# Wider small matmuls, tile constants by DMA, and norms moved at both ends of a fused encoder kernel

## What was changed

- Small matmuls get 128 rows and 128 columns: weights, operands and transposes are padded with zeros (the useful outputs stay the same), and PSUM is written on all partitions.
- Most small jobs lose `all_out`: they wait for their own bank alone. The turns of y in the linear block use four bank halves where there were two.
- The norm of batch 0 is taken by VectorE in the linear layer's block (`first_rows`), with an inverse root by integer shift and three Newton steps on VectorE. Its load in the last block is gone.
- In that block VectorE does the last add of each quarter, which GpSimd did for three of four.
- GpSimd's fills of constants in the last block become 13 DMAs from constant arrays; the fill of `vop` moves to a later step.
- In the last period VectorE takes the two inverse roots itself.

```diff
-        self.fcw = sb("w_fcw", [D + 1, 2, D])
-        self.backm = sb("w_backm", [D, BACKW])
+        self.xn = sb("w_xn", [P, NA, D])
+        self.wall = sb("w_all", [P, 512])
+        self.fcw = sb("w_fcw", [P, 2, P])
+        self.backm = sb("w_backm", [P, BACKW])
...
-                    if g >= 2:
-                        pe.wait_ge(y1_ok, g - 1)
+                    if g >= 4:
+                        pe.wait_ge(y1_ok, g - 3)
...
-                def finish(q):
-                    pool.wait_ge(scaled, q + 1)
-                    pool.tensor_tensor(pair(z, q), pair(sq, q), hrow[:, :, 2 * q:2 * q + 2, :], ALU.add).then_inc(h_ok, 1)
...
+                    ch.wait()
+                    tt(pair(z, q), pair(sq, q), hrow[:, :, 2 * q:2 * q + 2, :], ALU.add).then_inc(h_ok, 1)
+
+                def first_rows():
+
+                    src, sqr = pair(z, 0)[:, :, 0, :], pair(sq, 0)[:, :, 0, :]
+                    v.wait_ge(h_ok, 1)
+                    ch.step(red(xst[:, 0], src, AX.X, ALU.add))
+                    ch.step(ts(xst[:, 1], xst[:, 0], -1.0 / D, None, ALU.mult))
+                    ch.step(tt(w.xn[:], src, bcast(xst[:, 1], D), ALU.add))
+                    ch.step(tt(sqr, w.xn[:], w.xn[:], ALU.mult))
+                    ch.step(red(xst[:, 0], sqr, AX.X, ALU.add))
+                    ch.step(ts(xst[:, 2], xst[:, 0], 1.0 / D, EPS, ALU.mult, ALU.add))
+                    inverse_root(nc, ch, xst[:, 3], xst[:, 2], xst[:, 1])
+                    ch.step(tt(w.xn[:], w.xn[:], bcast(xst[:, 3], D), ALU.mult))
...
                 scale(2)
+                first_rows()
                 scale(3)
...
+                        sp.dma_start(qop[pad].bitcast(F32).rearrange("k n e q -> k (n e q)"), many("c_zeros", pad, NH * NE * LP // 2)).then_inc(late_ok, 16)
+                        sp.dma_start(kop[pad].bitcast(F32).rearrange("k n q -> k (n q)"), many("c_zeros", pad, NH * LP // 2)).then_inc(late_ok, 16)
+                        sp.dma_start(kop[low].bitcast(F32).rearrange("k n q -> k (n q)"), many("c_minus", low, NH * LP // 2)).then_inc(late_ok, 16)
+                        for e in range(NE):
+                            free_ = slice(32 * e + HD, 32 * e + 32)
+                            sp.dma_start(mk[free_].bitcast(F32).rearrange("k n q -> k (n q)"), many("c_pairs", free_, NH * LP // 2)).then_inc(late_ok, 16)
...
-                        mm = pe.transpose(bank()[0:D, (a - c[0]) * P:(a - c[0] + 1) * P], src[:, a, :], ident[:])
+                        m = min(2, NA - a)
+                        mm = pe.transpose(bank()[0:D * m, (a - c[0]) * P:(a - c[0] + 1) * P], src[:, a:a + m, :].rearrange("p a d -> p (a d)"), ident[:])
...
-                        gate(base, True)
+                        gate(base)
                         pe.wait_ge(squared, (p + 1) * 9 + FEATS.index((2, c)) + 1)
-                        mm = pe.matmul(bank()[0:HE, 0:FB], blkkb[:], squares[0:D, slot[2, c], :], start=True, stop=True)
+                        mm = pe.matmul(bank()[:, 0:FB], blkkb[:], squares[0:D, slot[2, c], :], start=True, stop=True)
...
-                        gate(base, True)
+                        gate(base, kind == "fc1" and c == 0)
                         i = int(kind == "fc2")
-                        mm = pe.matmul(bank()[0:D, 0:FB], fcw[:, i, :], (hx1 if i else fxt)[:, c * FB:(c + 1) * FB], start=True, stop=True)
+                        mm = pe.matmul(bank()[:, 0:FB], fcw[:, i, :], (hx1 if i else fxt)[:, c * FB:(c + 1) * FB], start=True, stop=True)
...
-                    if not att and not prev:
-                        pool.wait_ge(rstd, 1)
-                        pool.memset(kop[KT:P].bitcast(F32), 0.0).then_inc(late_ok, 1)
-                        pool.wait_ge(late_ok, 2)
-                        pool.memset(kop[KT:KB_], -1.0).then_inc(late_ok, 1)
-                        pool.wait_ge(late_ok, 3)
-                        pool.memset(mk[:], 1.0).then_inc(late_ok, 1)
...
                         if prev and s == FXNORM[2]:
-                            v.wait_ge(rstd, roots0 + 2)
+                            if att:
+                                v.wait_ge(rstd, roots0 + 2)
+                            else:
+                                v.wait_ge(var, variances(p) + 1)
+                                inverse_root(nc, ch, stat[:, 3], stat[:, 2], stat[:, 1])
```

More of the change, by code:

```diff
@@ L1007, in root @@
                     pool.tensor_tensor(stat[:, 3, c], stat[:, 2, c], mh[:], ALU.pow).then_inc(fr, 1)
-                def finish(q):
-                    pool.wait_ge(scaled, q + 1)
-                    pool.tensor_tensor(pair(z, q), pair(sq, q), hrow[:, :, 2 * q:2 * q + 2, :], ALU.add).then_inc(h_ok, 1)
[L1013 to L1019, removed]
+                for q in range(NQ):
+                    root(q)
             @block.vector
@@ L1817, in norms_before, with variances @@
         def norms_before(p):
-            if isinstance(p, int) and p <= 0:
-                return 1 + p
-            return p * 5 - 2 if isinstance(p, int) and p == B else p * 5 - 1
+            if p <= 0:
+                return 0
+            return p * 5 - 3 if p == B else p * 5 - 2
+        def variances(p):
+            if p <= 0:
+                return 0
+            return p * 3 - 2 if p == B else p * 3 - 1
         def periods(run):
@@ L1840, in _ @@
             def _(sp):
[L1841 removed]
+                for s_, c in ((xn_ok, 2), (exped, 2), (summed, PB), (free, 2), (acc_free, 2), (stored, 16), (spilled, 16), (result, 1)):
                     sp.sem_inc(s_, c)
@@ L1844, in run @@
                     c, d = p + 1, p - 1
-                    if pro:
+                    if pro and att:
                         src = xsrc(c)
@@ L1850, in run @@
                     if not att and not prev:
+                        many = lambda name, r, n: rows(t[name][0:n], r.stop - r.start)
+                        pad, low = slice(KB_, P), slice(KT, KB_)
+                        sp.dma_start(qop[pad].bitcast(F32).rearrange("k n e q -> k (n e q)"), many("c_zeros", pad, NH * NE * LP // 2)).then_inc(late_ok, 16)
[4 more added lines that the diff above has]
+                            sp.dma_start(mk[free_].bitcast(F32).rearrange("k n q -> k (n q)"), many("c_pairs", free_, NH * LP // 2)).then_inc(late_ok, 16)
+                        for x in (fxt, hx1):
+                            sp.dma_start(x[D + 1:P], many("c_zeros", slice(D + 1, P), LP)).then_inc(late_ok, 16)
+                            sp.dma_start(x[D:D + 1], many("c_ones", slice(D, D + 1), LP)).then_inc(late_ok, 16)
+                        sp.dma_start(pm[D:P], many("c_zeros", slice(D, P), LP)).then_inc(late_ok, 16)
+                        sp.dma_start(ot[LAST:P, :, NA - 1, :], many("c_ones", slice(LAST, P), NH * MIXW).rearrange("p (n w) -> p n w", n=NH)).then_inc(late_ok, 16)
                         for n in range(4):
@@ L2343, in run @@
                             put_values(NH - 1)
-                        if pro and s == XNORM[0]:
-                            v.wait_ge(h_load, (p + 2) * 16)
+                        if pro and att and s == XNORM[0]:
+                            v.wait_ge(h_load, (p + 1) * 16)
                             ch.step(red(statx[:, 0, 0:NA], hb[:], AX.X, ALU.add))
@@ L2355, in run @@
                                 put_values(PUT.index(s))
+                            if s == BOUND and not att:
+                                ch.step(nc.vector.memset(vop[:], 0.0))
+                                ch.step(nc.vector.memset(vop[:, :, :, HD:HD + 1], 1.0))
                             if s == FIRST_CHECK + 1 and not att:
@@ L2457, in consts @@
         "c_halves": half,
+        "c_zeros": np.zeros(NH * NE * LP // 2),
+        "c_ones": np.ones(LP),
+        "c_minus": np.full(NH * LP // 2, np.uint32(0xBF80BF80)).view(np.float32),
+        "c_pairs": np.full(NH * LP // 2, np.uint32(0x3F803F80)).view(np.float32),
         "c_cos": wt * np.cos(2 * np.pi * m / L),
```

117 lines of the change are left out of this document (49 added, 68 removed).

## What the kernel has to compute

```python
h = tok(x)                                  # patches, rfft, linear: (8, 1024+64.., 64)
h = concatenate([h, txt(x_txt, ...)], 1)    # (B=8, L=1165, 64)
h = h + attn(layernorm(h), ...)             # long convolution, gelu, linear, gelu, norm
# the last layer, which most of the time goes to:
sx = einsum('bsh,ndh->bnsd', xn, hl_w) + hl_b        # 4 heads of 16
q = einsum('bnsd,neod->bneso', sx, wq)               # 4 queries (experts) per head
k, v = sx @ wk.T, sx @ wv.T
att = softmax(q k^T * 4 + causal)                    # 1165 x 1165, 16 maps a batch
out = where(sx == 0, 0, att @ v)
mixed = sum over experts of out * softmax(out @ gate_w + gate_b)
fx = layernorm(mixed + sx of batches 0..3)           # per 16 columns
hx = relu(fx @ fc1_w.T + fc1_b); hx = hx @ fc2_w.T + fc2_b   # zeroed where fx == 0
hx = layernorm(hx + fx)
y = h + hx * softmax(hx @ fgate_w.T)
```

## Where the time went without the edit

| | us |
|---|---|
| median of three runs | 1572.8 |
| the profiled execution's own time | 1554.56 |
| its span | 1552.8 |
| TensorE busy in it | 1260.9 (81%) |
| VectorE busy | 827.8 (53%) |
| ScalarE busy | 834.1 (54%) |
| GpSimd busy | 424.4 (27%) |
| mean granted TensorE clock | 0.895 |

### One profiled run, no edit

How to read it: one execution, slowest core, us unless ns; L and a number is a source line. 1 busy time by engine, 2 the same in 40 slices (tenths; PEclk the granted TensorE clock), 3 DMA queues, 4 the chain that set the end, 5 groups by cost and what they waited for, 6 DMA issues and landing times.

```text
span 1552.8 us, 28784 instructions
## 1 busy us (share of the span) xinstructions
PE 1260.9 (81%) x11006; PEld 607.0 (39%) x11103; DVE 827.8 (53%) x1683; ACT 834.1 (54%) x1050; POOL 424.4 (27%) x621
## 2 busy tenths in 40 slices
PE   4896378851589988998999899899899989988942
PEld 3363276730235333433433334343443334333311
DVE  4745863276744634565365465548345544743443
ACT  0231134530256875676477567668746864875810
POOL 2000130037132214323132432432413232242421
PEclk9897689985589999999799999999987997999965
DMA  8999199503390082045008305502800550180000
GB/s 152 182 188 172 35 184 202 107 16 84 78 119 1 13 156 39 12 102 100 1 12 154 48 13 108 94 1 75 139 1 13 118 84 1 60 132 15 1 15 9
DMA packets 122173, 117.99 MB, mean 76 GB/s; under 512 B 74621, under 2 KB 91276, under 8 KB 121882
## 3 DMA queue, kind: packets, MB, share of 16 engines
q1 hardware_dynamic: 117988, 115.60, 39.6%
q10 hardware_dynamic: 3733, 0.60, 0.3%
q0 software_dynamic: 320, 0.04, 0.0%
HBM read 88.36 MB, written 22.95 MB: 72 GB/s over the span
## 4 chain that ended last, share of the span: by engine, by line
PE 41%; DVE 9%; ACT 7%; issue 5%; DMA 5%; POOL 5%; SPq 3%; POOLq 0%; DVEq 0%; ACTq 0%
PE b_pso L1969 14%; PE b_pss L1945 11%; ACT b_pb L2080 6%; POOL b_stat L2105 3%; PE b_psm L1996 3%; PE b_psm L2013 3%; DMA qk_parts_b<-b_qs 3%; PE b_psm L2027 3%; DMA b_qop<-bound_part 2%; PE b_psm L1928 2%; POOL b_pb L2124 2%; PE b_psm L2008 2%; PE b_psm L2005 2%; PE b_psm L2032 1%; SPq L1881 1%
## 5 line engine op out<-in xcount | busy, mean ns | idle before, releaser
L2080 ACT ACTIVATE b_pb<-b_pss 128x1024 f32<-128x1024 f32 (+2 forms) x736 | 663.2, 935 | 329.5 <-PE b_pss L1945 242.9
L2124 POOL TENSOR_SCALAR_AFFINE_SELECT b_pb<-b_pb 128x256 f32<-128x256 f32 (+1 forms) x544 | 225.0, 432 | 711.4 <-ACT b_pb L2080 703.7
L1969 PE MATMUL b_pso<-b_pb,b_vop 128*32 128x77 f32 (+4 forms) x5376 | 383.0, 393 | 35.8 <-POOL b_pb L2124 33.5
L1945 PE MATMUL b_pss<-b_qop,b_kop 128*128 128x512 bf16 (+3 forms) x1439 | 330.4, 336 | 29.0 <-issue 10.7
L1945 PEld LDWEIGHTS b_pss<-b_qop,b_kop 128*128 128x128 bf16 x1536 | 119.9, 102 | 237.6 <-ACT b_pb L2080 139.1
L1969 PEld LDWEIGHTS b_pso<-b_pb,b_vop 128*32 128x32 f32 x5376 | 116.4, 112 | 216.5 <-issue 163.6
L2309 DVE TENSOR_TENSOR b_ofm<-b_pso,b_mk 128x512 f32<-128x512 f32 (+1 forms) x96 | 51.7, 538 | 142.6 <-PE b_pso L1969 141.6
L2105 POOL TENSOR_TENSOR b_stat<-b_stat,b_mh 128x18 f32<-128x18 f32 x34 | 108.8, 3219 | 38.8 <-DVE b_stat L2381 27.3
L915 PE MATMUL psc<-tz,ub 128*64 128x128 f32 x1152 | 80.0, 283 | 44.5 <-DVE tz L1036 35.6
L2191 DVE COPY b_ot<-b_psm 128x336 f32<-128x336 f32 (+1 forms) x96 | 40.1, 418 | 118.0 <-PE b_psm L1996 117.7
L1996 PEld LDWEIGHTS b_psm<-w_mixer,b_ofm 128*128 128x128 f32 (+1 forms) x576 | 72.3, 194 | 60.7 <-issue 39.4
(11 more groups left out here) (383 smaller groups left out, 1534.9 us busy)
## 6 DMA issues: line engine op xcount, KB each, us to landing
b_qop<-qk_parts_b SPq DMA_DIRECT2D x192, 144.0 KB
tz<-taps SPq DMA_DIRECT2D x64, 304.0 KB, 9.6
x<-in_x SPq DMA_DIRECT2D x16, 1024.0 KB, 13.1
qk_parts_b<-b_qs SPq DMA_DIRECT2D x16, 864.0 KB, 5.0
b_kop<-qk_parts_b SPq DMA_DIRECT2D x192, 36.0 KB
b_mk<-b_mskf SPq DMA_DIRECT2D x128, 36.0 KB, 4.3
qk_parts_b<-b_ks SPq DMA_DIRECT2D x8, 432.0 KB, 3.9
n_late<-id_d SPq DMA_DIRECT2D x1, 2400.0 KB, 9.4
```

The costliest lines, as they stand in the source:

```text
L1945: mm = pe.matmul(pss[:, u % 2, b, col:col + w], lhs, qop[:, n, e, q0:q0 + w], start=True, stop=True, skip_group_check=True)
L1969: mm = pe.matmul(pso[VW * ee:VW * (ee + 1), (3 * n + x) % 2, q0 - QT * x:q0 - QT * x + w], vop[0:r, j, n, :], pb[0:r, slot_, b, cc:cc + w] ...
L2080: nc.scalar.activation(pb[:, s % PB, 0:nb, 0:w], pss[:, s % 2, 0:nb, 0:w], ACT.Exp, scale=float(HD) ** 0.5).then_inc(exped, 1)
L2124: ins = pool.affine_select(out=v_, in_=v_, compare_op=ALU.is_ge, fill=0.0, base=0, pattern=pat, channel_multiplier=-1)
```

## Expected

Attention was taken as bound by TensorE, the opening and last period by step-by-step chains. Opening 15, last period 12, middle 8 and clock 10 sum to 45 us less; 40 taken off 1572.8 gave 1533 us, range 1510 to 1558.

## Measured

Run time went down by 3.2%.

The kernel after takes 1521.4 us (median of four runs, 1511.4 to 1523.9) against 1570.5 us for the kernel before in the same series: ratio 0.968, 95% interval 0.9614 to 0.9745. That is faster by about 49 us. The profiled executions lie closer together, with spans of 1552.8 and 1519.4 us, since the profiled execution before was shorter (1554.6 us) than all four of these timed runs (1561.6 to 1576.6).

The account below looks back on a forecast made before the run.

Parts of the forecast that it names:

- The opening: Before attention: norm moved to the linear block 8 us, shorter casts 5, fewer bank waits 2; 15 us gained together.
- GpSimd's fills go to DMA, so the cast ... should fall towards the 0.37: First batch's preparation: the cast of 3.98 us beside the fills, and the two after it, get shorter; 5 us gained.
- the worst case: Whole kernel: clock falls oftener, 10 us dip every period, and 2.5 MB of fills delay placing; 1585 us, slower 0.04.
- The first turn: First batch's norm moves into the linear block, which ends 3 us later; turn at about 373, not 380.92: 8 us gained.
- The last period: Final chain: two roots moved to VectorE 8 us, fc1 and evacuation with two banks in flight 3.5; about 12 together.
- The roots: Final period: two GpSimd roots of 6.41 and 6.37 us become eleven small VectorE operations; 8 us gained.
- The gain from fc1 and fc2 no longer waiting for each evacuation: Final period: with two banks in flight the fc1 chain goes by TensorE alone; 3.5 us gained.
- The waits in the periods: Middle periods: a few evacuation waits of some 0.5 us go, about 1 us in each of eight periods; 8 us.
- The clock: Attention: if jobs filling all rows and columns count as more activity, half of some 26 us goes, say 10.
- The other side: Whole kernel: fuller jobs make the clock fall oftener and fills delay the first batch's placing; 1585 us, slower 0.04.

## Review

### Why the total was right while its terms were wrong

The prediction was 1533 us with 1510 to 1558, and 1521.4 was measured. As a total it holds, but by luck: one large term had the wrong sign, and others that were too small made up for it. By the profiles, whose spans differ by 33 us and not by the 49 of the medians, the opening lost 32 us, attention gained 46 and the end gained 20.

**The main cause.** Attention gained most: TensorE's small jobs lost most of their waits, and with 128 rows and columns they kept TensorE's clock at its upper level. From first score to last sum it is 1006.8 us in place of 1052.7, and the clock is at its lower level for about 24 us in place of 96. Undone one at a time in a kernel whose fills were repaired, the widths cost 32 us of the kernel's time and the waits 26, of which about 21 lie in attention. Each figure is uncertain by 10 to 12 us, so 32 and 21 agree with the 46 gained there, and whether the two help each other cannot be told.

**The opening: predicted 15 us less, measured 32 more. This is the step that failed**, in the words "GpSimd's fills go to DMA, so the cast ... should fall towards the 0.37". The computing did gain it: the cast fell to 0.35 us, the two after it (1.13 and 1.58 us) as well, and counted from the start of VectorE's work in the linear block the last bound was ready after 79.9 us in place of 94.8. But the fills, 2.9 MB by DMA on the queue that also spills and places the first batch, were priced at nothing in the sum, and their delay stood only in the worst case. Two of them go over 31 partitions, 1.4 MB, and went through one DMA engine of sixteen, row after row, from 374 to 437 us. In the middle of it the DMA engines were busy for 0.11 to 0.14 of their time, the queue's later issues stood for up to 11.7 us each, and the spill that attention waits for was issued at 443.6 us, 58 us after its data was written. With the same bytes in pieces of 16 and 15 rows (48 and 15 for 63, 48 and 3 for 51) the DMA share at the same time was 1.05, the first score came at 417.0 us in place of 464.7, and the kernel took 1472.6 us. With only the 31-row fills and one single row moved to GpSimd (one run) the first score came at 417.6; with only two one-row fills moved there (one run) it stayed at 458.5.

The Trainium skill, page "DMA: Bandwidth & Descriptors", section "Why a DMA increments its semaphore by 16 and not by 1", says that the number of engines is the largest number up to 16 that divides the slowest dimension of both sides. By that rule 31 rows would go through one engine, 16 rows through sixteen and 15 through fifteen. The trace agrees: between the bursts of the smaller fills the DMA share is 0.06 to 0.07, one engine of sixteen, and the 31 rows of the larger fill took 50 us one after the other where 16 and 15 rows took 11. Which engine it was, no run here shows.

**The first turn: 8 us predicted from the move of batch 0's norm, 7 measured, of which the norm gives about 1.** Counted from the start of VectorE's work in the linear block, the first turn (transpose) of batch 0 by TensorE came after 54.3 us in place of 61.6, so the number was nearly right and its reason wrong. With the norm alone put back in the last block it is 55.8. The gain stays with the rest of the change; what goes away there is VectorE standing beside GpSimd: a scale of 18 columns took 1.53 us and products 3.76 us in the kernel before, where GpSimd had roots and adds, and the scale of the first norm took 3.57 us beside a fill of 7.77. Their like take 0.17 and 1.35 us after. I had counted these stalls for the linear block but not as the whole of the gain. That they are all of it was not tried alone.

**The last period: 12 us predicted, 19.6 measured.** The roots were sized well: 8 predicted, 7.3 measured when they alone went back to GpSimd (55.4 against 48.1 us behind the last sum). The gain from fc1 and fc2 no longer waiting for each evacuation was put too small: 3.5 predicted, 11.4 measured with those waits put back. I had taken fc1 and fc2 at the low clock's 1.55 us a pair. Without the waits the clock rose, and the last pair took 0.91 us; with the waits alone put back every pair took 1.65 and the clock stayed low from 3 us behind the last sum to the end.

**The waits in the periods: 8 us predicted, about 21 measured** with the gates put back alone. I sized them from the waits that the chain of before shows, some 0.5 us a time, about two a period. With the old waits a period (from one spill of the queries to the next) takes 130.1 us in the mean, without them 127.7, so over 2 us a period, not one.

**The clock: 10 us predicted as half of 26, about 32 measured** with the narrow jobs alone put back. The mechanism was right, the doubt about it too large. In the kernel with the narrow jobs the granted clock fell from 1.00 to 0.50 right behind a stretch in which TensorE was busy 4.79 of 5 us; at the same place in the kernel with wide jobs it was busy 4.68 of 5 us and the clock stayed at 1.00. Four long low stretches came back, and the mean granted clock of every run was 0.901 to 0.913 in place of 0.928 to 0.933. The page "TensorE: Matmul & The Clock Gate" of the Trainium skill, Part 1, ties the gate to how busy TensorE has been. Busy time alone does not account for this case: with the same work and almost the same busy share, filling the unused rows and columns kept the clock. Narrow rows alone lowered it in part (0.913 to 0.922), narrow columns alone did not (0.930 to 0.935). In time they cost 13 and 8 us, each uncertain by 11 to 12.

**The other side.** The worst case named two things, a clock that falls oftener and fills that delay the placing. The first did not come: the clock fell less. The second came true, for about 41 us at the first score, in a kernel that was still faster by 49.

**The best kernel** of the study, within the noise, is the one after with its fills in shapes that share out: 1472.6 us, ratio 0.9472 (0.9429 to 0.9515) to before, where the change has 0.968. With the norm of batch 0 back in the last block it is no slower (0.9444, 0.9389 to 0.9499), so that part of the change could be left out.

### What to carry to other kernels

Give a DMA a row count that shares out over the engines: two fills of 31 rows held the first score up by about 41 us here (143.3 us after VectorE's start in the linear block, against 102.0 with 16 + 15 rows). When issues on a queue take long, look at what was issued before them and at the DMA share in short windows; here the issue that stood was the victim.

When a prediction sums several terms, look at each term in the profile after, even where the total comes out: here an error of 47 us in one was hidden by 28 us and 8 us in others, and finding it took the ratio from 0.968 to 0.947.

If the granted clock falls while TensorE is busy, see what shapes run there. Widening small matmuls to 128 by 128 kept the clock here, and the total of TensorE's weight loads rose only from 607.0 to 612.7 us.

### What the hardware showed that I had not expected

- Two DMAs over 31 partitions went through one engine and slowed a whole queue: 43 to 45 GB/s at a share of 0.11 to 0.14 (0.06 between the bursts of others), against 173 GB/s at 1.05 with the same bytes in other pieces.
- A DMA of 4.5 KB stood 11.7 us in issue behind them, and 0.25 us without them.
- TensorE's clock fell to 0.50 right behind 5 us in which TensorE was busy for 96% of the time. Narrow rows alone lowered the mean granted clock in part, narrow columns alone did not, and both together most: 0.901 to 0.913, in place of 0.928 to 0.933.
- Moving two roots of 6.4 us off GpSimd and onto VectorE gained 7 us in the last period and lost 17 us, uncertain by 10, when it was done in all of them.
